# An eight-core language-model layer on Trainium2: P loaded first, the opening transfers split over two queues and spread behind the gathers, P summed by two additions, and new orders of the work on three engines

## The chip, the cores and the metric

The kernel runs on all 8 cores of one Trainium2 chip. Each core takes two of the 16 sequences of 128 tokens; nothing passes between the cores. The metric is the device time in microseconds (us) of the slowest core, and the median over runs is what is compared.

## What is computed

The reference looks up 128-element embeddings, lifts them to 512 columns with P, adds a gated linear-attention block on the layer-normed result, and adds a feed-forward block whose weights are stored as 4-bit codes with a scale for each 32 of them:

```python
h = emb(x) @ P.T                                   # E[token_ids], P is 512 x 128
proj = layernorm(h) @ w_in.T                       # q, k, v, a, g, 512 columns each
q = q * rsqrt(mean(q*q per head) + eps);  k = tanh(k);  a = clip(sigmoid(a + 2), 0.6, 0.9995)
state[s] = a[s] * state[s-1] + k[s]*v[s]           # per chunk written with cumprod and cumsum
h = h + (sigmoid(g) * (q * memory) + (1 - sigmoid(g)) * v) @ w_out.T
gate, up = layernorm(h) @ Wg.T, layernorm(h) @ Wu.T   # Wg, Wu, Wd dequantized, 4096 wide
h = h + (gelu(gate) * up) @ Wd.T
```

## The kernel before

The program is written by hand, one list of instructions for each engine, with semaphores between them. There is no scheduler: the order in each list is the order of the calls in the source. The tokens of a core are two tiles `t` of 128; the attention columns are two units `u` of 256. The kernel has three stretches.

**The opening.** SyncE (SP) starts the token ids, P and the first piece of w_in. TensorE turns a row of counts into a column, VectorE (DVE) makes the identity matrix and from the ids the row numbers (`rows`), and GpSimd (POOL) gathers the embedding rows of the two tiles with two indirect DMAs (line 263). TensorE turns P (line 600) and makes the mean of P over its 512 rows (line 603) from `p_sum`, a VectorE reduction (line 917); VectorE subtracts it (line 919), which gives `pc`, a P that already holds the layer norm's centring. `keep_warm` (line 464) is a matmul of zeros whose result nobody reads.

**The attention.** w_in comes in ten pieces of 512 KB. `fold(i)` (line 490) multiplies piece i with `pc`, eight matmuls in the profile's count; ScalarE (ACT) copies the product into one of 5 slots (`copy_wc`, line 321); `make_piece(i)` (line 498) multiplies it with the scaled and turned embeddings `embs_t`, and ScalarE takes the result out of PSUM (square, copy, sigmoid, tanh). `make_h` (line 472) makes h for the statistics of the first layer norm (lines 768, 769), from which `scale_emb` (lines 773, 775) makes the scaled embeddings, `turn_embs` (line 482) turns them and `copy_embs` (line 314) copies them. `open_sum` (line 478) puts h into the PSUM banks of the sum again, and `project` (line 530) adds the attention output once VectorE has given `y_ready`. On VectorE stand the two scans for each unit and the elementwise work between them (lines 781 to 847), mixed with the unpacking of the 4-bit codes (lines 692 to 704) and the work on their scales: the maxima (line 929), GpSimd's maximum over the partitions (line 274), the factors (lines 731 to 736), ScalarE's scaling to 16 bits (line 409) and the remainder (lines 741, 746). The scales in two parts are stored to memory and read back by GpSimd (lines 277, 257).

**The feed-forward.** TensorE does 16 steps of gate and up (line 551) and down (line 576) without a stop, fed by ScalarE's conversion of the codes (`convert`, line 299) and VectorE's multiplications with the scales (lines 717, 722). Its first steps are taken tile by tile: tile 0 first, with the turning of tile 1 (`turn_x2(1)`, line 538) between two of its groups of matmuls.

What sets the order of the transfers is SP's list. The second piece of w_in waits for `rows_ready`, that is for the row numbers; the scales (768 KB) wait for `pool_zero`, which GpSimd sets by a memset behind both gathers; all else up to the third group of codes is started as fast as the queue takes it:

```python
sp.wait_ge(rows_ready, 1)
load_w_in(1)
sp.wait_ge(pool_zero, 1)
sp.dma_start(flat(scales_sb), all_scales).then_inc(scales_in, 16)
load_w_in(2); load_packed(0); load_w_in(3); load_packed(1)
for j in range(4, N_PIECES):
    load_w_in(j)
sp.dma_start(flat(w_out_sb), w_out).then_inc(w_out_in, 16)
```

Of the kernel before, what the change touches and what calls it, by code (L numbers as in the profile page):

```python
# [61 lines left out]
WARM_FIRST, WARM_P = 6, 2  # L62
# [31 lines left out]
def lm_layer(nc, ids, table, p_rows, w_in, w_out, all_scales, packed, scale_parts, out):  # L94
    with ExitStack() as ctx:
# [53 lines left out]
        mean = sb("mean", [P, P], F32)  # L149
        p_sum = sb("p_sum", [P, P], F32)  # L150
# [54 lines left out]
        dve_step = sem("dve_step")  # L205
# [16 lines left out]
        def _(sp):  # L222
# [16 lines left out]
            load_w_in(2)  # L239
            load_packed(0)  # L240
            load_w_in(3)
            load_packed(1)
            for j in range(4, N_PIECES):
                load_w_in(j)
            sp.dma_start(flat(w_out_sb), w_out).then_inc(w_out_in, 16)
            for g in range(2, GROUPS):
                load_packed(g)
# [6 lines left out]
        def _(pool):  # L254
# [7 lines left out]
            for t in range(TT):  # L262
# [24 lines left out]
        def _(act):  # L287
# [102 lines left out]
            nc.scalar.dma_start(last_row[:, :], table[VOCAB - 1:VOCAB, :]).then_inc(last_in, 16)  # L390
            act.wait_ge(zeros_ready, 1)
            nc.scalar.activation(warm[:, 0:1], bias[:, 0:1], ACT.Sqrt)
            act.wait_ge(p_turned, 1)
            nc.scalar.activation(pt_sb, ps[:, PT_BANK, :], ACT.Copy).then_inc(pt_copied, 1)
            copy_wc(0)
            copy_emb(0)
            copy_emb(1)
            first_std(0)
            first_std(1)
            copy_wc(1)  # L400
# [3 lines left out]
            copy_wc(2)  # L404
            square(1)
            act.wait_ge(s_up_ready, 1)
            act.wait_ge(scales_in, 16)
            for m in range(MATS):
                nc.scalar.activation(parts_sb[:, 0, m, :], scales_sb[:, m, :], ACT.Copy, scale=s_up[:, m:m + 1])\
                    .then_inc(scales_scaled, 1)  # L410
            copy_wc(3)
            query(0)
            act.wait_ge(sum_made, UNITS)
            nc.scalar.activation(flat(rms[:, :, :]), ps[:, SUM_BANK, 0:UNITS * SUMS], ACT.Sqrt, bias=bias[:, 2:3],
                                 scale=1.0 / HEAD_DIM).then_inc(rms_ready, 1)
            query(1)
            copy_wc(4)
# [3 lines left out]
            copy_wc(5)  # L421
            key(0)
            value(0)
            convert(0, 0)
            copy_wc(6)
            decay(1)
            rates(1)
            copy_wc(7)
            key(1)
            value(1)  # L430
            copy_wc(8)
            copy_wc(9)
            nc.scalar.activation(sg[:, 0, :], piece(0, G), ACT.Sigmoid).then_inc(g_sig, 1)
            for t in range(TT):
                last_gate(t)
            convert(0, 1)
            nc.scalar.activation(warm[:, 2:3], bias[:, 0:1], ACT.Sqrt)
            second_std(0)
            second_norm(0)
            x2_high(0)  # L440
            convert(0, 2)
            convert(1, 0)
# [4 lines left out]
            for t in range(TT):  # L447
                copy_h(t)
            for s in range(STEPS):
                g = s // 2 + 1  # L450
                ffn_gelu(s)
                if s % 2 == 0 and g < GROUPS:
                    convert(g, 1)
                ffn_high(s)
                if s % 2 == 0 and g < GROUPS:
                    convert(g, 2)
# [4 lines left out]
        def _(pe):  # L461
# [122 lines left out]

            pe.wait_ge(ones_ready, 1)
# [5 lines left out]
            pe.wait_ge(zeros_ready, 1)  # L591
            keep_warm(WARM_FIRST)
# [466 lines left out]
```

## Time and profile before

| what | value |
|---|---|
| time, median of 3 runs | 184.78 us |
| the three runs | 184.26, 184.78, 210.07 us |
| the profiled execution, its own time | 184.83 us |
| its span, slowest core | 183.0 us |
| spans of the 8 cores | 181.0 to 183.0 us |
| TensorE matmul busy | 174.5 us, 95% of the span |
| TensorE weight load busy | 139.3 us, 76% |
| VectorE busy | 134.9 us, 74% |
| ScalarE busy | 89.6 us, 49% |
| GpSimd busy | 10.0 us, 5% |

The span runs from a core's first instruction to its last; 1.83 us of the profiled execution's time lie around it. Busy shares are means over three stretches with different limits, so what a wait costs is read from its own stretch. All times in the profile are counted from the start of the span of the core that is named.

### The profile page before, as it was taken

The page shows a single profiled execution, that of the slowest core. Times are in us where ns is not written, and L with a number is a line of the kernel's source. Part 1 is how long each engine was busy: PE and PEld are TensorE (multiplying, and loading weights), DVE is VectorE, ACT ScalarE, POOL GpSimd, SP SyncE. Part 2 cuts the span into 40 slices and gives each one's busy share as a digit, 9 for nine tenths or more (in the row PEclk, how much of TensorE's full clock was granted, in tenths as well). Part 3 has the DMA queues.
Part 4 walks back from the last instruction along what each step waited for, and adds up shares of the span by engine and source line. Part 5 has one row for each costly group of instructions (what it writes and reads, how often), then busy time and mean ns, then how long its engine had stood idle before and what let it go on. Part 6 is the DMA issues. An engine that isn't in the chain of part 4 may idle for free.

```text
span 183.0 us, 3239 instructions; the slowest of 8 cores (181.0 to 183.0 us)
## 1 busy us (share of the span) xinstructions
PE 174.5 (95%) x1356; PEld 139.3 (76%) x1356; DVE 134.9 (74%) x207; ACT 89.6 (49%) x110; POOL 10.0 (5%) x19
## 2 busy tenths in 40 slices
PE   6959999999888999999999999999999999999994
PEld 3526898885368997878878787787878878787762
DVE  5317989798797999999999779597787953603113
ACT  3112559738386964747717715653561574111200
POOL 3400110010000100101001001000100000000000
PEclk9987999999999999999999999999999999999999
DMA  4889999859000343602705500700510000000003
GB/s 47 272 232 314 334 354 337 345 144 205 0 5 0 77 98 90 164 8 90 172 0 137 126 0 0 175 0 0 140 36 0 0 4 0 0 4 0 0 4 115
DMA packets 4976, 18.43 MB, mean 101 GB/s; under 512 B 705, under 2 KB 962, under 8 KB 4834
## 3 DMA queue, kind: packets, MB, share of 16 engines
q1 hardware_dynamic: 3600, 11.01, 18.9%
q0 software_dynamic: 1360, 7.21, 16.0%
q8 instruction: 11, 0.18, 0.4%
q14 instruction: 3, 0.02, 0.0%
q10 hardware_dynamic: 2, 0.00, 0.0%
HBM read 16.91 MB, written 1.31 MB: 100 GB/s over the span
## 4 chain that ended last, share of the span: by engine, by line
PE 88%; DVE 6%; DMA 3%; issue 1%; POOL 1%; ACT 0%; DVEq 0%
PE ps L551 45%; PE ps L576 23%; PE ps L490 9%; PE ps L498 4%; DMA early<-table,rows 3%; PE ps L530 2%; PE ps L472 2%; DVE w L717 1%; DVE w L722 1%; PE ps L478 1%; PE ps L514 1%; DVE stats L860 1%; POOL early L263 1%; PE ps L505 0%; PE ps L523 0%
## 5 line engine op out<-in xcount | busy, mean ns | idle before, releaser
L551 PE MATMUL ps<-x2T,w 128*128 128x256 f16 (+1 forms) x480 | 43.5, 251 | 0.6 <-DVE w L722 0.6
L551 PE MATMUL ps<-x2T,early 128*128 128x256 f16 x384 | 43.2, 273 | 0.0
L551 PEld LDWEIGHTS ps<-x2T,w 128*128 128x128 f16 x480 | 39.0, 98 | 4.6 <-DVE w L722 0.8
L551 PEld LDWEIGHTS ps<-x2T,early 128*128 128x128 f16 x384 | 37.6, 98 | 4.4
L882 DVE SCALAR_TENSOR_TENSOR region<-region,undo,ps 128x512 f32<-128x512 f32 x16 | 12.0, 747 | 24.3 <-PE ps L551 24.3
L388 ACT ACTIVATE region<-region 128x512 f16<-128x512 f32 x16 | 10.1, 631 | 33.8 <-DVE region L882 33.8
L299 ACT ACTIVATE early<-codes 128x2048 f16<-128x2048 fp8e4 x12 | 22.7, 1895 | 0.0
L299 ACT ACTIVATE w<-codes 128x2048 f16<-128x2048 fp8e4 x12 | 22.7, 1902 | 0.0
L576 PE MATMUL ps<-w,region 128*128 128x256 f16 (+1 forms) x144 | 22.1, 308 | 0.0
L576 PE MATMUL ps<-early,region 128*128 128x256 f16 (+1 forms) x144 | 21.8, 308 | 0.0
L381 ACT ACTIVATE region<-ps,undo 128x512 f32<-128x512 f32 x16 | 10.9, 682 | 22.1 <-PE ps L551 22.1
L490 PE MATMUL ps<-early 128*128 128x256 f32 x80 | 19.2, 388 | 0.3 <-DVE early L919 0.3
L576 PEld LDWEIGHTS ps<-w,region 128*128 128x128 f16 x144 | 14.1, 98 | 6.7
L576 PEld LDWEIGHTS ps<-early,region 128*128 128x128 f16 x144 | 14.1, 98 | 6.8
L490 PEld LDWEIGHTS ps<-early 128*128 128x128 f32 x80 | 15.4, 196 | 3.8 <-issue 1.0
L717 DVE TENSOR_TENSOR w<-w,scl 128x2048 f16<-128x2048 f16 x12 | 14.6, 1220 | 0.1
L722 DVE TENSOR_TENSOR early<-early,scl 128x2048 f16<-128x2048 f16 x12 | 14.7, 1222 | 0.0
L717 DVE TENSOR_TENSOR early<-early,scl 128x2048 f16<-128x2048 f16 x12 | 14.7, 1222 | 0.0
L722 DVE TENSOR_TENSOR w<-w,scl 128x2048 f16<-128x2048 f16 x12 | 14.6, 1218 | 0.0
L888 DVE TENSOR_TENSOR region<-region 128x512 f16<-128x512 f32 x16 | 11.0, 688 | 1.4 <-ACT region L388 1.4
L257 POOL DMA_DIRECT2D scl<-scale_parts x8 | 4.1, 518 | 97.4 <-DVE w L722 65.1
L498 PE MATMUL ps<-embs_t,wc 128*128 128x256 f32 x36 | 8.8, 381 | 0.0
(124 smaller groups left out, 143.4 us busy)
## 6 DMA issues: line engine op xcount, KB each, us to landing
scl<-scale_parts POOLq DMA_DIRECT2D x8, 768.0 KB, 6.0
early<-w_in SPq DMA_DIRECT2D x10, 512.0 KB, 12.2
packed_sb<-packed SPq DMA_DIRECT2D x8, 384.0 KB, 9.2
w_out_sb<-w_out SPq DMA_DIRECT2D x1, 1024.0 KB, 19.7
w<-all_scales SPq DMA_DIRECT2D x1, 768.0 KB, 7.7
scale_parts<-w POOLq DMA_DIRECT2D x1, 768.0 KB, 9.3
early<-p_rows SPq DMA_DIRECT2D x1, 256.0 KB, 4.3
out<-h SPq DMA_DIRECT2D x1, 256.0 KB, 2.1
```

Of the source, the lines that this page charges most:

```text
L257: nc.gpsimd.dma_start(scl[:, g % 2].rearrange("p s m w -> p (s m w)"), src)\
L299: nc.scalar.activation(slots[g % SLOTS][:, 1, m], src, ACT.Copy, scale=CODE_UNIT)\
L381: nc.scalar.activation(th[:, s % 2, :], ps[:, GATE_BANK + 2 * (s % 2), :], ACT.Gelu_apprx_tanh, scale=undo[:, 0:1]).then_inc(gelu_done, 1)
L388: nc.scalar.activation(inter[:, s % INTER_SLOTS, 0, :], th[:, s % 2, :], ACT.Copy).then_inc(inter_hi, 1)
L490: last = nc.tensor.matmul(ps[:, FOLD_BANK + i % 2, 0:UCP], pc[:, kt, :], w_in_sb[:, i, kt, :], start=(kt == 0), stop=(kt == KT - 1))
L498: last = nc.tensor.matmul(dst, wc[:, i % WC_SLOTS, c * P:(c + 1) * P], embs_t[:, :].rearrange("p (t s) -> p t s", t=TT), start=True, stop= ...
L551: last = nc.tensor.matmul(ps[:, GATE_BANK + 2 * b + m, i * TOK + first:i * TOK + first + count], w[:, ws, m, kt // 2, at:at + P], x2T[:, x ...
L576: last = nc.tensor.matmul(ps[:, bank, 0:count], inter[:, b, xs, at:at + P], w[:, ws, 2, i, col:col + count], start=(s == 0 and i == 0 and ...
L717: V_.tensor_tensor(by_half(slots[g % SLOTS][:, 0, m]), by_half(slots[g % SLOTS][:, 1, m]), scl[:, g % 2, 0, m, :].unsqueeze(1).broadcast_t ...
L722: V_.tensor_tensor(low, low, scl[:, g % 2, 1, m, :].unsqueeze(1).broadcast_to([P, 4, GW]), ALU.mult)\
L882: V_.scalar_tensor_tensor(th[:, b, :], th[:, b, :], undo[:, 1:2], ps[:, GATE_BANK + 2 * b + 1, :], ALU.mult, ALU.mult).then_inc(inter_read ...
L888: V_.tensor_tensor(inter[:, i, 1, :], th[:, s % 2, :], inter[:, i, 0, :], ALU.subtract)\
```

## The change

The change touches the opening and the attention; the feed-forward keeps its orders but for ScalarE's first step.

- **Transfers.** SP starts P first, then the last row of the table, then w_in's second piece without a wait. ScalarE starts the ids and w_in's first piece. The third piece waits for a memset that now stands behind the first gather, the scales wait for GpSimd's first maximum over the partitions, which stands behind the second gather. The scales, once ahead of the third piece, now follow it; w_out stands ahead of the last three pieces.
- **The opening.** The zeros are made first, so TensorE starts with two matmuls of zeros, and three more follow the row numbers' matmuls (before: six and two, now five in all). The identity is made after the row numbers. P is summed by two additions, and its mean is made ahead of P's turning.
- **TensorE.** The first two folds follow each other, and six stand ahead of the first `make_piece` where three stood. One `open_sum` moves behind two projections.
- **ScalarE.** The scaling of the scales moves ahead of `copy_embs`; the conversions of the first two groups of codes move ahead (five of them stand before the feed-forward where four stood, and one more is done: none is left in the first step).
- **VectorE.** The maxima of the scales move ahead of the first statistics, the factors ahead of the scaled embeddings; the scans and elementwise steps of the two units are mixed otherwise; the second statistics of tile 1 move behind `scale_low(0, 1)`; the undo factors move to the end.

```diff
-WARM_FIRST, WARM_P = 6, 2
+WARM_FIRST, WARM_IDS = 2, 3
...
-            sp.dma_start(ids_sb[:, :], ids).then_inc(ids_in, 16)
             sp.dma_start(flat(p_sb), p_rows).then_inc(p_in, 16)
-            load_w_in(0)
-
-            sp.wait_ge(rows_ready, 1)
+            sp.dma_start(last_row[:, :], table[VOCAB - 1:VOCAB, :]).then_inc(last_in, 16)
             load_w_in(1)
+
             sp.wait_ge(pool_zero, 1)
+            load_w_in(2)
+
+            sp.wait_ge(pool_zero, 2)
             sp.dma_start(flat(scales_sb), all_scales).then_inc(scales_in, 16)
...
+            gather(0)
             nc.gpsimd.memset(gmax[:, :], 0.0).then_inc(pool_zero, 1)
+            gather(1)
...
+            nc.scalar.dma_start(ids_sb[:, :], ids).then_inc(ids_in, 16)
+            nc.scalar.dma_start(flat(w_in_sb[:, 0]), w_in[0]).then_inc(w_in_in[0], 16)
...
             first_std(1)
-            copy_wc(1)
+            copy_wc(3)
+            split_scales()
             copy_embs(0)
             copy_embs(1)
...
-            V_.tensor_reduce(p_sum[:, :], p_sb.rearrange("p k e -> p e k"), AX_X, ALU.add).then_inc(p_summed, 1)
+            own.run(V_.tensor_tensor(p_pairs[:, :, :], p_sb[:, 0:2, :], p_sb[:, 2:4, :], ALU.add))
+            V_.tensor_tensor(p_sum[:, :], p_pairs[:, 0, :], p_pairs[:, 1, :], ALU.add).then_inc(p_summed, 1)
...
             second_stats(1)
             second_variance(1)
-            scale_low(0, 1)
             norm_factors(1)
```

The transfers that SP starts, before (`early` holds w_in's pieces of 128x1024 and P of 128x512, `w` the scales, `packed_sb` the codes):

```order
L231 DMA ids_sb<-ids 128x2
L232 DMA early<-p_rows 128x512
L224 DMA early<-w_in 128x1024
L224 DMA early<-w_in 128x1024 [waits rows_ready]
L238 DMA w<-all_scales 128x1536 [waits pool_zero]
L224 DMA early<-w_in 128x1024
L229 DMA packed_sb<-packed 128x3072
```

And the same place after the change:

```order
L232 DMA early<-p_rows 128x512
L233 DMA last_row<-table 1x128
L225 DMA early<-w_in 128x1024
L225 DMA early<-w_in 128x1024 [waits pool_zero]
L240 DMA w<-all_scales 128x1536 [waits pool_zero]
L225 DMA early<-w_in 128x1024 x2
L230 DMA packed_sb<-packed 128x3072
```

The first piece has left this list, the second has lost its wait, and the scales stand behind the third piece.

TensorE from the first fold to the first pieces, before (`early` to `ps` of 128x256 is a fold, `emb_t` is make_h, `embs_t` is make_piece):

```order
L490 MATMUL ps<-early 128x256 [waits w_in_in0,pc_ready]
L490 MATMUL ps<-early 128x256 x3
L468 MATMUL ps<-ident,early 128x128 [waits emb_ready]
L468 MATMUL ps<-ident,early 128x128 [waits emb_ready,pt_copied]
L472 MATMUL ps<-early,emb_t 128x512 [waits emb_copied] x2
L490 MATMUL ps<-early 128x256 [waits w_in_in1]
L490 MATMUL ps<-early 128x256 x3
L482 MATMUL ps<-ident,early 128x128 [waits embs_ready] x2
L490 MATMUL ps<-early 128x256 [waits wc_copied,w_in_in2]
L490 MATMUL ps<-early 128x256 x3
L498 MATMUL ps<-embs_t,wc 128x2x128 [waits wc_copied,embs_copied]
```

And after, from the second fold on:

```order
L511 MATMUL ps<-early 128x256 [waits w_in_in1]
L511 MATMUL ps<-early 128x256 x3
L489 MATMUL ps<-ident,early 128x128 [waits emb_ready]
L511 MATMUL ps<-early 128x256 [waits wc_copied,w_in_in2]
L511 MATMUL ps<-early 128x256 x3
L489 MATMUL ps<-ident,early 128x128 [waits emb_ready,pt_copied]
L493 MATMUL ps<-early,emb_t 128x512 [waits emb_copied] x2
L511 MATMUL ps<-early 128x256 [waits wc_copied,w_in_in3]
L511 MATMUL ps<-early 128x256 [waits wc_copied,w_in_in4]
L503 MATMUL ps<-ident,early 128x128 [waits embs_ready] x2
L511 MATMUL ps<-early 128x256 [waits wc_copied,w_in_in5]
L519 MATMUL ps<-embs_t,wc 128x2x128 [waits wc_copied,embs_copied]
```

(The rows of a fold's other matmuls are left out from the fourth fold on.) Three folds have moved ahead of the first piece, and no turning of an embedding stands ahead of the second fold any more.

ScalarE behind the second of the first norm's roots, after the change:

```order
L334 ACTIVATE rstd<-mv,bias 128x1 [waits var_ready]
L329 ACTIVATE wc<-ps 128x256 [waits wc_made]
L402 ACTIVATE w<-w,s_up 128x512 [waits scales_in,s_up_ready]
L402 ACTIVATE w<-w,s_up 128x512 x2
L322 ACTIVATE embs_t<-ps 128x128 [waits embs_turned] x2
L338 ACTIVATE region<-ps 128x512 [waits piece_made]
```

Before, the copies of the scaled embeddings (`embs_t`) came straight behind one `wc` copy, and the three scalings (`w<-w,s_up`) stood four instructions further on, behind both squares.

## Rows read from the trace of the kernel before

**Rows 1.** The cores' spans and mean granted TensorE clock, two of eight

```profile
core 1: 182.1 us, clock 1.000
core 4: 183.0 us, clock 0.991
```

**Rows 2.** Core 4, chain that ended last: start us, us, what

```profile
5.70 5.91 DMA early<-table,rows
...
12.38 3.00 PE ps L472 x4
...
19.46 1.73 PE ps L498 x8
...
42.88 1.72 PE ps L478 x4
44.59 3.52 PE ps L530 x8
...
56.64 1.51 PE ps L551 x24
58.16 0.46 PE ps L538 x4
```

**Rows 3.** Core 4, one stretch: us, busy by engine, PEclk, DMA share, GB/s

```profile
13.00:14.00 1.00, 1.00 (x2) 0.37 (x2) 0.30 (x1) 0.00 (x0) 0.00 (x0) 0.50 0.94 307
```

**Rows 4.** Core 1, chain that ended last

```profile
7.65 0.85 PE ps L464 x2
8.50 3.45 PE ps L490 x8
...
12.58 1.98 PE ps L472 x4
...
16.74 1.74 PE ps L490 x8
18.48 1.73 PE ps L498 x8
```

**Rows 5.** Core 4, timeline, DMA issues of SP: start us, us, what

```profile
1.64 2.60 SPq L224 DMA_DIRECT2D early<-w_in  x2
...
6.82 0.33 SPq L238 DMA_DIRECT2D w<-all_scales  x1
...
7.20 0.43 SPq L224 DMA_DIRECT2D early<-w_in  x1
```

**Rows 6.** Core 4, DMA issues of short stretches: KB, us from issue to landing

```profile
early<-w_in SPq DMA_DIRECT2D x1, 512.0 KB, 5.2
...
early<-w_in SPq DMA_DIRECT2D x1, 512.0 KB, 5.4
...
w<-all_scales SPq DMA_DIRECT2D x1, 768.0 KB, 7.7
...
early<-w_in SPq DMA_DIRECT2D x1, 512.0 KB, 8.6
```

**Rows 7.** Core 4, two stretches, columns as in rows 3

```profile
15.00:20.00 5.00, 5.00 (x23) 4.17 (x22) 4.49 (x10) 1.01 (x4) 0.80 (x1) 0.89 1.02 323
20.00:25.00 5.00, 5.00 (x32) 4.56 (x30) 4.35 (x15) 4.05 (x8) 0.00 (x0) 1.00 1.01 344
```

**Rows 8.** Core 4, timeline: start us, us, engine, line, operation, [idle before, releaser]

```profile
5.52 1.03 DVE L917 TENSOR_REDUCE p_sum<-early 128x128 f32<-128x512 f32 x1 [1.32 <-DMA early<-p_rows]
...
17.09 1.75 DVE L929 TENSOR_REDUCE pmax<-w 128x3 f32<-128x1536 f32 x1
...
17.83 0.44 ACT L314 ACTIVATE embs_t<-ps 128x128 f32<-128x128 f32 x2
...
20.96 0.17 DVE L736 TENSOR_SCALAR s_up<-s_w 128x3 f32<-128x3 f32 x1
...
21.72 1.94 ACT L409 ACTIVATE w<-w,s_up 128x512 f16<-128x512 f32 x3
...
39.53 0.42 DVE L812 TENSOR_TENSOR region<-region 128x256 f32<-128x256 f32 x1
...
48.14 0.70 DVE L860 BATCH_NORM_STATS2 stats<-ps 128x6 f32<-128x512 f32 x1 [1.01 <-PE ps L530]
```

More of the change, by code:

```diff
@@ L261, in _, with gather @@
             pool.wait_ge(rows_ready, 1)
-            for t in range(TT):
+            def gather(t):
                 nc.gpsimd.indirect_dma_start(
@@ L403, in _ @@
             square(0)
-            copy_wc(2)
+            query(0)
+            copy_wc(4)
             square(1)
[L406 to L415, printed above, removed]
             query(1)
-            copy_wc(4)
+            query_rms()
+            copy_wc(5)
             nc.scalar.activation(warm[:, 1:2], bias[:, 0:1], ACT.Sigmoid)
@@ L420, in _ @@
             rates(0)
-            copy_wc(5)
             key(0)
             value(0)
+            copy_wc(6)
             convert(0, 0)
-            copy_wc(6)
-            decay(1)
             rates(1)
             copy_wc(7)
+            decay(1)
+            copy_wc(8)
             key(1)
             value(1)
-            copy_wc(8)
+            convert(0, 1)
             copy_wc(9)
[L433 to L436, printed above, removed]
+            first_gate()
+            last_gate(0)
+            last_gate(1)
             nc.scalar.activation(warm[:, 2:3], bias[:, 0:1], ACT.Sqrt)
+            convert(0, 2)
+            convert(1, 0)
             second_std(0)
@@ L440, in _ @@
             x2_high(0)
[L441 to L442 removed]
+            convert(1, 1)
+            convert(1, 2)
             second_std(1)
@@ L446, in _ @@
             nc.scalar.activation(warm[:, 3:4], bias[:, 0:1], ACT.Gelu_apprx_tanh)
-            for t in range(TT):
-                copy_h(t)
+            copy_h(0)
+            copy_h(1)
+            act.wait_ge(undo_ready, 1)
             for s in range(STEPS):
@@ L596, in _ @@
                              start=True, stop=True).then_inc(last_spread, 1)
+            pe.wait_ge(p_summed, 1)
+            nc.tensor.matmul(ps[:, MEAN_BANK, 0:P], mean[:, :], p_sum[:, :], start=True, stop=True)\
+                .then_inc(mean_made, 1)
+            pe.wait_ge(p_in, 16)
             pe.wait_ge(ident_ready, 1)
-            pe.wait_ge(p_in, 16)
             for kt in range(KT):
@@ L601, in _ @@
             last.then_inc(p_turned, 1)
-            pe.wait_ge(p_summed, 1)
-            nc.tensor.matmul(ps[:, MEAN_BANK, 0:P], mean[:, :], p_sum[:, :], start=True, stop=True)\
-                .then_inc(mean_made, 1)
-            keep_warm(WARM_P)
             pe.wait_ge(pc_ready, 1)
             fold(0)
+            fold(1)
             turn_emb(0)
+            fold(2)
             pe.wait_ge(pt_copied, 1)
@@ L649, in _ @@
             make_last_piece(1)
-            for t in range(TT):
-                open_sum(t)
+            open_sum(0)
             pe.wait_ge(w_out_in, 16)
@@ L656, in _ @@
             project(1, 0).then_inc(attn_made, 1)
+            open_sum(1)
             project(0, 1)
@@ L897, in _ @@
             V_.memset(mean[:, :], 1.0 / D).then_inc(ones_ready, 1)
-            V_.memset(zeros[:, :], 0.0).then_inc(zeros_ready, 1)
-            dve.wait_ge(iota_turned, 1)
-            own.run(V_.tensor_tensor(ident[:, :], iota[:, :], ps[:, IOTA_BANK, 0:P], ALU.is_equal))
+            for i, value in enumerate((2.0, LN_EPS, RMS_EPS, LN_EPS * 2.0 ** (-2 * X_EXP))):
+                last = V_.memset(bias[:, i:i + 1], value)
+            last.then_inc(bias_ready, 1)
             dve.wait_ge(ids_in, 16)
```

108 lines of the change are left out of this document (66 added, 42 removed).

## The prediction

> **What bounds the kernel now.** I read the spans of the cores first, then the chain of waits on the slowest core and on an ordinary one, then the DMA issues with their landings and the timeline of the opening. All eight spans lie within 2 us; core 4 is the slowest at 183.0, core 1 stands for the ordinary ones at 182.1 [rows 1]. Behind `turn_x2(1)` at 58.16 us TensorE runs to the end of core 4 without a stop [rows 2], so the last 183.0 - 58.16 = 124.8 us hang on nothing but the moment at which that point is reached. From the first `make_piece` (19.46) on TensorE is nearly as full: it waits only around the projections. So I follow three points: where the first fold starts, where the pieces start, and where `turn_x2(1)` starts.
>
> On core 4 the opening hangs on the second gather, 5.91 us from its start to its landing; behind it TensorE had stood still, its clock fell to 0.50 of full, which is 1.2 GHz [rows 3], and `make_h` took 3.00 us where core 1 took 1.98 [rows 2, 4]. On core 1 no gather is on the chain: it is TensorE's own list, and its first fold took 3.45 us where a later one took 1.74 [rows 4], so it ran at 1.2 GHz too. The pieces start at 18.48 there.
>
> **The change, part by part.** *P and its sum.* The reduction took 1.03 us; of the two additions the first has the shape of the 0.42 us row, the second is smaller, so together at most 0.84 [rows 8], 0.2 to 0.4 saved. With P started 0.4 us earlier, its mean made ahead of its turning and no `keep_warm` pair (0.85 us [rows 4]) ahead of the first fold, VectorE and TensorE would be ready for it at about 7.0 where core 1 was at 8.50. What is late next is the first piece. Before it landed 1.64 + 5.2 = 6.84 us, alone behind P; the second, started at about 3.9, landed at 9.3 [rows 5, 6]. Now both are under way at once from two queues. The trace of before shows no such pair. From below the first piece lands at 6.9, from above with the second at 9.3 less the earlier start of P, 8.9. I take 7.8, since neither queue should get more than half.
>
> The Trainium skill speaks against this edit (DMA: Bandwidth & Descriptors, section Issuing engines are not separate DMA queues): transfers started by different engines run on the same 16 DMA engines and interleave, so a second issuer saves issue time only. No row of before has two such queues at work. By it the first fold waits for a share of the second piece as well; the sum from rows for that is the third rival.
>
> *The first two folds.* On core 1 the clock rose near the end of the first fold, by its length of 3.45 us close to 12 us [rows 4]. I take 12.2 for the rise, a little later, since less stands ahead of the folds now. From 7.8 to 12.2 TensorE does half of 4.4, 2.2 us' worth; both folds are 3.46 us' worth, so they end at 12.2 + 1.26 = 13.5. Both gathers (11.6 on core 4) have landed by then, so core 4's stop and its second slow stretch go.
>
> *To the first piece.* From 13.5: one turning and a fold 1.9, `make_h` twice 1.9 (0.44 us each matmul by core 1's 1.98 for four, less a wait), two folds 3.5: 20.8; two turnings 0.35: 21.1. The sixth fold then needs piece 5 of w_in. Ahead of and with the third piece 2,560 KB were started before, and the same 2,560 KB now (P, three pieces, scales); it landed at 7.20 + 8.6 = 15.8 [rows 5, 6]. Up to piece 5 come three pieces and one group of codes more, 1,920 KB or 1.97 MB, which at 323 to 344 GB/s [rows 7] takes 5.9 us: 21.7. The fold ends at 21.7 + 1.7 = 23.4, take 23.5. That many folds done, core 4 was before at 19.46 + 3 x 1.73 = 24.65, core 1 at 23.67 [rows 2, 4]. Gain 1.15 and 0.2. Piece 5's landing also caps it: had the clock risen at once, the folds would still end near 23.4 on core 4.
>
> *The scales.* They land last of those 2,560 KB now, at 15.8 where they landed at 6.82 + 7.7 = 14.5 [rows 5, 6]. Queued behind ScalarE's wait for their factors are `copy_embs` and so every piece. The chain: maxima 1.75 to 17.6; both first statistics, free by then on VectorE, to about 19.5; five short instructions 1.0; ScalarE's three scalings 1.94; the copies 0.44 [rows 8]: 23.0. The pieces start at 23.5, so this costs nothing, by 0.5 us only. It is the first rival.
>
> *From the first piece to `turn_x2(1)`.* Before 58.16 - 19.46 - 5.19 = 33.51 us on core 4, without the three folds. TensorE's work there is the same. Of its waits one of 1.0 before the turning of tile 0 is partly filled by the `open_sum` that moved there (half of 1.72, 0.86), and the wait for the second up weights (0.64 us) goes, as `scale_low(0, 1)` no longer stands behind the second statistics, 0.7 us [rows 2, 8]. New are a wait of 0.55 for the last `copy_wc`, which is now straight behind its fold, and 0.4 for tile 1's norm, whose statistics moved back. On VectorE the list from the scales' landing to `y_ready` is about 27.5 us long and full, so it gives the projections their start at about 43.3 to 44, where TensorE arrives at 23.5 + 19.5 = 43.0: up to 1.0 lost. Gains of 0.9 and 0.6 against 0.55, 0.4 and 0.5 come to nothing: 33.5, with 32.8 to 34.5 as ends.
>
> *Not on the chain.* The earlier codes' conversions run in ScalarE's idle time, the undo factors ahead of the feed-forward cost VectorE 0.5 us with tile 1's first matmuls as cover, and the wait that they give ScalarE ends before the first gelu. If the cover is gone they cost those 0.5 us. In the feed-forward nothing changes.
>
> **The sum.** `turn_x2(1)` at 23.5 + 33.5 = 57.0 on a core like core 4. Of eight cores one will have a later rise of the clock or slower memory; I add 0.5. The span is 57.5 + 124.8 = 182.3, and with the 1.83 us around it 184.1. Against the profiled execution's 184.83 that is -0.7; that execution is as good as the median, 184.78.
>
> **The rivals.** *First, slower: the scales.* The mechanism is ScalarE's list, with the scaling ahead of `copy_embs`. Its price is nothing up to a landing of 16.3 us and one for one beyond; VectorE's full list up to `y_ready` moves with it. It beats the gain once the scales land after 17.5. For it: the last queued of 2,560 KB, and two queues beside GpSimd's gathers. Against: the same bytes as before. At a landing of 18.3 the pieces start at 25.5 and the time is 184.1 + 2.0 = 186.1.
>
> *Second: the clock stays low.* Five matmuls of zeros for eight, and a wait of some us ahead of the first fold. If both folds run wholly at 1.2 GHz they end at 7.8 + 6.9 = 14.7, and the sixth at 24.0: 184.6; if the third does too, 185.5. For it: core 4's 0.50 behind a wait [rows 3]. Against: after 7.8 the folds follow each other. The Trainium skill says the same of a TensorE that has been idle for too long (TensorE: Matmul & The Clock Gate, Part 1: the idle state runs at 1.2 GHz); core 4's `make_h` at 3.00 us agrees [rows 2].
>
> *Third: the two queues share the bytes so that piece 0 lands with piece 1.* First fold at 8.9: both end at 14.0, the sixth at 23.5 to 23.7, 184.2.
>
> *Fourth, a larger gain.* Memory as on the fastest core, with piece 5 at 20 and a VectorE that keeps up: pieces at 22, no new waits, 182.4. Over 2% (181.1) would need 3.7 us from the stretch before 58.16. TensorE's own list does not hold that much: even full clock from 7.8 on gives 11.3 + 7.3 + 0.35 + 1.7 = 20.7, and piece 5 forbids it.
>
> *That the change does not do what it says:* the two additions and the earlier P are overtaken by piece 0's landing, which my sum has already.
>
> **How the numbers follow.** The forecast of 184.1 with its own range of 183.2 to 185.0 gets 0.50; the scales 0.17 (185 to 188); the clock 0.14 (184.6 to 185.5); the shared queue 0.08 (184.2); the larger gain 0.11 (181.5 to 183.2). A range from 182.3 to 186.3 leaves out half of the larger gain and a third of the scales' rival, with a little of what I did not think of. A measurement of this kernel can tell about 2% from no change. Faster by over that is the far end of the larger gain, 0.05; slower (188.5) the far end of the scales', 0.05; the rest, 0.90, lies within.
>
> **What would show it.** Right: the first fold starts at 7.5 to 8.2, released by the first piece; it and the second last 5 to 6.5 us together; the scales land near 16; the sixth fold starts near 21.7 and waits for its piece on the slower cores; the first `make_piece` starts at 23 to 24; `turn_x2(1)` at 56.3 to 57.5; and behind it the same 124.8 us. Wrong: `make_piece` released by ScalarE's copy of the scaled embeddings, which is the scales' rival; a first fold past 8.8; a third fold longer than 2 us; projections that wait over 1 us for VectorE; or a stop in the feed-forward.

## The result, and the profile after

| | before | after |
|---|---|---|
| time, median | 196.67 us (4 runs: 184.26, 184.78, 208.55, 210.07) | 210.99 us (4 runs: 210.92 to 211.21) |
| ratio | | 1.1453, 95% interval 1.1377 to 1.1528 |
| the profiled execution, its own time | 184.83 us | 210.92 us |
| its span, slowest core | 183.0 us | 209.1 us |
| VectorE / ScalarE busy, slowest core | 134.9 / 89.6 us | 134.8 / 89.8 us |

Against before's two executions near 184.5 us the kernel is slower by 14.5%, where 184.1 us was forecast; the medians of all executions, 210.99 and 196.67 us, are 7.3% apart. Ratios here compare executions in which neither half of the chip (a die: cores 0 to 3 or 4 to 7) lay over 1% behind the other at a lower clock, while medians and counts take in every execution.

The cores' spans and mean granted clock, after; [rows 1] has two of them before:

```profile
core 0: 183.4 us, clock 1.000
core 1: 183.8 us, clock 1.000
core 2: 209.0 us, clock 0.857
core 3: 209.1 us, clock 0.856
core 4: 183.9 us, clock 1.000
core 5: 181.4 us, clock 0.998
core 6: 183.4 us, clock 1.000
core 7: 184.4 us, clock 1.000
```

Six cores stand near where before's stood, at 181.4 to 184.4 us, with a median of 183.6 where before's eight had 182.0. Two stand 25 us later, and they are a pair with a clock of 0.857 on the mean. In all six executions whose cores are on record one or more of the pairs (0,1), (2,3), (4,5), (6,7) looked like this, now one pair and now another, up to all four: 28 of 48 cores at 207.4 to 209.7 us, the other 20 at 181.4 to 185.6.

Core 2 in stretches (us, busy time of PE, PEld, DVE, ACT, POOL, then granted clock, DMA share, GB/s), and core 0 in one of the same stretches:

```profile
25.00:30.00 5.00, 5.00 (x33) 4.61 (x32) 5.00 (x9) 3.78 (x8) 0.62 (x1) 1.00 0.98 312
30.00:35.00 5.00, 4.47 (x22) 3.65 (x20) 3.08 (x7) 4.99 (x9) 0.00 (x0) 0.92 1.02 359
35.00:40.00 5.00, 4.96 (x21) 4.26 (x22) 3.45 (x7) 1.95 (x5) 1.08 (x2) 0.81 0.82 203
60.00:100.00 40.00, 40.00 (x362) 32.89 (x361) 35.37 (x47) 21.34 (x23) 1.54 (x3) 0.81 0.31 80
100.00:140.00 40.00, 40.00 (x283) 30.54 (x281) 27.50 (x34) 16.47 (x15) 1.02 (x2) 0.81 0.20 50
```

```profile
60.00:100.00 40.00, 40.00 (x394) 34.12 (x391) 39.93 (x52) 22.32 (x24) 1.68 (x4) 1.00 0.38 95
```

The granted clock is the third number from the right; the first count, (x362) on core 2, is that of the matmuls. From 60 to 100 us TensorE is busy without a stop on both cores, and core 2 gets 362 matmuls into the 40 us where core 0 gets 394, at a granted clock of 0.81. That is neither of the two levels that [rows 3] and its neighbours showed. The clock fell at 33 us, ahead of the feed-forward, and came back at 193 us in the middle of it. The chain of core 2 shows both ends (start us, us, what):

```profile
62.37 14.18 PE ps L572 x168
...
79.69 6.30 PE ps L572 x48
86.00 3.15 PE ps L597 x18
...
193.08 5.24 PE ps L572 x48
198.32 7.83 PE ps L597 x54
```

The same 48 matmuls took 6.30 us and later 5.24, 1.20 times as long. From 62.37, the end of `turn_x2(1)`, to about 193 us that is 130.6 x (1 - 1/1.20) = 21.8 us. Core 2 needed 209.0 - 62.37 = 146.6 us behind that point where core 0 needed 124.6, so 22.0 more, and the sum closes. Core 0 had reached that point at 58.84, 3.5 us ahead: 0.5 us of them stood already at the ninth fold (35.04 against 34.52), the other 3.0 came behind it at the lower clock.

What the undisturbed cores did is told by core 0, TensorE's timeline (start us, us, engine line op, names, [idle before, releaser]):

```profile
7.89 5.38 PE L511 MATMUL ps<-early 128*128 128x256 f32 x16
...
16.77 3.62 PE L511 MATMUL ps<-early 128*128 128x256 f32 x16
...
21.38 1.99 PE L511 MATMUL ps<-early 128*128 128x256 f32 x8 [0.77 <-DMA early<-w_in]
23.21 2.75 PE L519 MATMUL ps<-embs_t,wc 128*128 128x256 f32 x12
...
34.52 1.99 PE L511 MATMUL ps<-early 128*128 128x256 f32 x8 [1.16 <-DMA early<-w_in]
...
42.61 1.16 PE L526 MATMUL ps<-embs_t,wc 128*128 128x128 f32 x8 [0.47 <-ACT wc L329]
...
51.17 0.66 PE L559 MATMUL ps<-ident,xn 128*128 128x128 f32 x4 [0.28 <-ACT xn L373]
...
58.18 0.66 PE L559 MATMUL ps<-ident,xn 128*128 128x128 f32 x4 [0.61 <-ACT xn L373]
```

The first two folds are one block of 5.38 us from 7.89 on; core 1's first fold alone had taken 3.45 [rows 4]. The sixth fold (21.38) and the ninth (34.52) waited for their pieces of w_in. turn_x2(1) came at 58.18, as on core 4 before [rows 2], and behind its end lay 183.4 - 58.84 = 124.6 us, as there (124.4). So a core with full clock lost its time, if any, ahead of that point: on the six of them the starts of turn_x2(1) run from 56.3 to 59.3 us.

The scales on core 0, from VectorE's and ScalarE's timelines (the start of the first maximum, the scalings, the copies), and the two transfers at issue (KB, us to landing):

```profile
14.04 1.75 DVE L791 TENSOR_REDUCE pmax<-w 128x3 f32<-128x1536 f32 x1 [1.67 <-DMA w<-all_scales]
```

```profile
18.98 1.94 ACT L402 ACTIVATE w<-w,s_up 128x512 f16<-128x512 f32 x3
20.82 0.43 ACT L322 ACTIVATE embs_t<-ps 128x128 f32<-128x128 f32 x2
```

```profile
w<-all_scales SPq DMA_DIRECT2D x1, 768.0 KB, 5.7
...
ids_sb<-ids ACTq DMA_DIRECT2D x1, 1.0 KB, 3.2
```

They landed at 8.31 + 5.7 = 14.0 us, and the copies that every piece needs were over at 21.3, 2 us before the first piece. Core 0 had them first: on the eight cores the first maximum started between 14.0 and 16.4 us, with a median of 16.0, and the copies were over 1.3 to 2.0 us before the first piece.

### The profile page after: what moved, and what is told of

It is laid out like the page before. It is cut to its first block, busy times and chain, and to the rows that moved or that the text cites. A ratio compares the mean times of both kernels' runs of the same rounds, so it can differ in the third digit from the quotient of the medians.

```text
span 209.1 us, 3234 instructions; the slowest of 8 cores (181.4 to 209.1 us)
## 1 busy us (share of the span) xinstructions
PE 201.1 (96%) x1353; PEld 153.1 (73%) x1353; DVE 134.8 (64%) x208; ACT 89.8 (43%) x110; POOL 8.9 (4%) x19
## 4 chain that ended last, share of the span: by engine, by line
PE 87%; DMA 8%; POOL 1%; SPq 1%; DVE 1%; issue 1%; ACT 0%; POOLq 0%
PE ps L572 48%; PE ps L597 23%; DMA early<-w_in 6%; PE ps L511 5%; PE ps L519 4%; PE ps L551 4%; DMA ids_sb<-ids 2%; POOL early L268 1%; PE ps L499 1%; PE ps L535 1%; PE ps L526 1%; PE ps L559 1%; PE ps L544 1%; SPq L225 0%; DVE h L1025 0%
## 5 line engine op out<-in xcount | busy, mean ns | idle before, releaser
L572 PE MATMUL ps<-x2T,w 128*128 128x256 f16 (+1 forms) x480 | 51.6, 279 | 0.0
L572 PE MATMUL ps<-x2T,early 128*128 128x256 f16 x384 | 50.7, 301 | 0.0
L572 PEld LDWEIGHTS ps<-x2T,w 128*128 128x128 f16 x480 | 44.0, 109 | 7.2 <-issue 0.7
L572 PEld LDWEIGHTS ps<-x2T,early 128*128 128x128 f16 x384 | 41.3, 107 | 8.1
L597 PE MATMUL ps<-w,region 128*128 128x256 f16 (+1 forms) x144 | 26.6, 349 | 0.0
L597 PE MATMUL ps<-early,region 128*128 128x256 f16 (+1 forms) x144 | 24.6, 333 | 0.0
L511 PE MATMUL ps<-early 128*128 128x256 f32 x80 | 21.1, 419 | 2.3 <-DMA early<-w_in 2.3
L307 ACT ACTIVATE early<-codes 128x2048 f16<-128x2048 fp8e4 x12 | 22.7, 1895 | 0.0
L597 PEld LDWEIGHTS ps<-w,region 128*128 128x128 f16 x144 | 15.7, 109 | 9.5 <-issue 7.4
L597 PEld LDWEIGHTS ps<-early,region 128*128 128x128 f16 x144 | 15.1, 105 | 8.5 <-issue 4.6
L511 PEld LDWEIGHTS ps<-early 128*128 128x128 f32 x80 | 16.4, 210 | 6.3 <-DMA early<-w_in 3.4
## 6 DMA issues: line engine op xcount, KB each, us to landing
early<-w_in SPq DMA_DIRECT2D x9, 512.0 KB, 12.6
```

The lines of the kernel that those rows point to most:

```text
L307: nc.scalar.activation(slots[g % SLOTS][:, 1, m], src, ACT.Copy, scale=CODE_UNIT)\
L511: last = nc.tensor.matmul(ps[:, FOLD_BANK + i % 2, 0:UCP], pc[:, kt, :], w_in_sb[:, i, kt, :], start=(kt == 0), stop=(kt == KT - 1))
L572: last = nc.tensor.matmul(ps[:, GATE_BANK + 2 * b + m, i * TOK + first:i * TOK + first + count], w[:, ws, m, kt // 2, at:at + P], x2T[:, x ...
L597: last = nc.tensor.matmul(ps[:, bank, 0:count], inter[:, b, xs, at:at + P], w[:, ws, 2, i, col:col + count], start=(s == 0 and i == 0 and ...
```

## The experiments

18 runs of ten different kernels were made, on five chips (which of them, if any, gave the result is not known). Theory K: the new program draws the hold of 160 us everywhere. Its rival, theory C: the hold belongs to the chip that the result was taken on. Theory L in the first four texts asks which part of the program draws it. Beside that stood the question what each part of the change does where no such hold comes.

**The parts, put into the kernel before.** b0 is before itself. b1 has the new list of transfers (the diff's blocks on SP's list and on the gathers, and ScalarE's two transfers), b2 the new opening (matmuls of zeros, identity, P's sum, mean ahead of the turning), b3 the new sequences on the engines with before's transfers and opening.

> The kernel before, unchanged, for the spans and granted clocks of all its cores in every run. Theory L (the clock limit is drawn by the kernel's own load early in the run): few pairs of cores at a granted clock of 0.86, at most a third of them, and the others at 181 to 183 us; runs at 184 to 185 us or, with one pair or more limited, 208 to 211. Theory C (the limit comes from the chip and the moment, whatever the kernel): the same share of limited pairs as in the other three kernels of this set, more than half, and a median near 210.

> The kernel before with the transfers of after alone (P first, ids and piece 0 from ScalarE, piece 2 and the scales behind one gather each, w_out ahead of pieces 7 to 9). Theory L with the transfers as the cause: more than half of the pairs of cores limited to 0.86, median 210 to 212. Theory L with another part as the cause: as the kernel before, unlimited cores at 182 to 186 us (the ids land 1.5 us late behind the first piece, as in the trace of after). Theory C: the same share as the copy of before.

> The kernel before with the opening of after alone (zeros first, two and three matmuls of zeros for six and two, identity behind the row numbers, P summed by two additions, its mean ahead of its turning). Theory L with the opening as the cause: more than half of the pairs limited, median 210 to 212. With another part as the cause: as before, unlimited cores at 180.5 to 183 us. Theory C: the same share as the copy of before.

> The kernel after with the transfers and the opening of before, so that only the new orders on TensorE, VectorE and ScalarE behind the first fold are left. Theory L with the sequences as the cause (six folds ahead of the first piece, all engines full together between 15 and 35 us): more than half of the pairs limited, median 210 to 212. With another part as the cause: as before, unlimited cores at 181 to 185 us. Theory C: the same share as the copy of before.

| kernel | median us | ratio to before |
|---|---|---|
| b0, before itself | 187.94 | 1.0016 (0.9985 to 1.0047) |
| b1, transfers | 188.32 | 1.0041 (1.0015 to 1.0067) |
| b2, opening | 187.16 | 0.9965 (0.9939 to 0.9990) |
| b3, sequences | 189.75 | 1.0114 (1.0066 to 1.0163) |

Before itself takes 187.9 us on this chip, 3 us more than in the result. The profile of b0 says why, core 0 in stretches:

```profile
15.00:20.00 5.00, 4.98 (x25) 4.12 (x24) 4.79 (x15) 2.00 (x7) 0.80 (x1) 1.00 0.98 322
20.00:25.00 5.00, 5.00 (x29) 4.58 (x28) 4.66 (x11) 3.25 (x7) 0.00 (x0) 0.84 0.98 325
25.00:30.00 5.00, 5.00 (x21) 4.23 (x20) 3.77 (x9) 3.52 (x8) 1.22 (x1) 0.81 1.00 343
30.00:35.00 5.00, 5.00 (x23) 4.25 (x22) 2.53 (x5) 3.54 (x7) 0.00 (x0) 0.81 0.98 364
35.00:40.00 5.00, 5.00 (x26) 4.37 (x25) 4.68 (x9) 2.71 (x5) 1.12 (x2) 0.97 0.69 175
```

The same 0.81, for some 15 us on cores 0 to 3, and in two or three shorter pieces on cores 4 to 7. So there is a short hold as well; over b0's executions cores with it stood at a median of 184.4 us, the few without at 181.1, a price of 3.3. Within it the clock can fall further. On cores 3, 5 and 6 it stood at 0.50 for about 3 us, though TensorE did not stop, and these are the slowest three, at 185.7 to 186.9 us where the others took 183.7 to 184.4. Core 3:

```profile
25.00:28.00 3.00, 3.00 (x9) 2.38 (x9) 3.00 (x7) 0.78 (x2) 1.22 (x1) 0.50 1.05 318
```

Among the matmuls just before stand 16 of only 4 columns (`head_mask`, line 514), at 0.81; whether they bring the fall was not tested.

Of executions over 200 us, b0 and b1 had none in 12 each, b2 one in 12, b3 none in 7, and before 2 in 29. But these three are of another kind than the result's: all four cores of one die were slow, at mean clocks of 0.82 to 0.91, where the result had pairs at 0.856. So on this chip neither the parts nor before had the pairs' hold, and what theory L and theory C expected, one part or all kernels near 210 us, did not come. The sequences alone cost 1.1%: they want six pieces ahead of the first product, and these still come in the old order, so that b3's third fold waits 1.4 to 3.9 us for its piece.

**The whole, and the whole less one part.** a0 is after itself, a1 after with before's transfers, a2 after with before's opening:

```diff
a1:
+            sp.dma_start(ids_sb[:, :], ids).then_inc(ids_in, 16)
             sp.dma_start(flat(p_sb), p_rows).then_inc(p_in, 16)
-            sp.dma_start(last_row[:, :], table[VOCAB - 1:VOCAB, :]).then_inc(last_in, 16)
-            load_w_in(1)
+            load_w_in(0)
+            sp.wait_ge(rows_ready, 1)
+            load_w_in(1)
...
a2:
-WARM_FIRST, WARM_IDS = 2, 3
+WARM_FIRST, WARM_P = 6, 2
...
+            V_.tensor_reduce(p_sum[:, :], p_sb.rearrange("p k e -> p e k"), AX_X, ALU.add).then_inc(p_summed, 1)
```

> The kernel after, unchanged, beside the kernel before on one chip. Theory C (whether and how long the clock is held at 0.81 belongs to the chip and the moment): here most cores are held for some us only, granted clocks 0.97 to 1.0, spans 183 to 189 us, and the time is 188 to 191 us, 0.5 to 2% over the kernel before. Theory K (the new program itself brings the long hold of 160 us): clocks of 0.86 on at least one pair of cores in nearly every run, median 210 to 212 us, while the kernel before beside it stays at its own level.

> The kernel after with the transfers of before (starts, queues and waits); new opening and new orders stay. Theory C: spans like those of the copy of after, 1 us less if the late ids (3.2 to 3.5 us for 1.8) and the late pieces were what its unlimited cores lost: 187 to 189.5 us. Theory K with the transfers as the cause: the long hold is gone here and there in the copy of after. Theory K with the sequences as the cause: median 210 to 212 here too.

> The kernel after with the opening of before (six and two matmuls of zeros, identity first, P summed by the reduction, its mean behind its turning); new transfers and new orders stay. Theory C: 0.3 to 1.5 us over the copy of after, 188.5 to 191.5 us, as the opening alone took 0.7 us off the kernel before. Theory K with the opening (earlier start of dense fp32 matmuls) as the cause: the long hold is gone here and there in the copy of after.

| kernel | median us | ratio to before |
|---|---|---|
| a0, after itself | 187.73 | 0.9972 (0.9934 to 1.0010) |
| a1, old transfers | 189.51 | 1.0023 (0.9957 to 1.0090) |
| a2, old opening | 188.08 | 0.9966 (0.9938 to 0.9995) |

After itself had no long hold in 11 executions. Theory K fell as it was put: the program does not draw the hold everywhere. Its ratio of 0.9972 is not clear of 1. One of a2's 11 executions and two of a1's were over 200 us, with a whole die slow as in b2 (in one of a1's the other die as well); before had none in 27. The profile of a0 shows cores beside each other with and without a short hold:

```profile
core 3: 183.5 us, clock 0.992
core 4: 182.3 us, clock 1.000
...
core 6: 186.0 us, clock 0.979
```

On this chip none of 216 cores of before escaped the hold; 16 of 88 of after did, at a median of 182.7 us. The mean span was 184.31 against 185.17. The mean granted clock of all cores was 0.987 for after and 0.977 for before. So here the gain is fewer and shorter holds, not work that ends earlier.

**The ninth fold's wait.** Theory W: the 1.16 us wait for piece 8 comes from w_out's 1 MB ahead of it, and 0.5 to 1.5 us are to be had. c1 puts w_out behind the last three pieces. c2 aims at the row numbers, which came later since the ids landed later: ids at the head of SP's list, the table's last row from ScalarE. c3 has both edits.

```diff
c1:
-            sp.dma_start(flat(w_out_sb), w_out).then_inc(w_out_in, 16)
             load_w_in(7)
             load_w_in(8)
             load_w_in(9)
+            sp.dma_start(flat(w_out_sb), w_out).then_inc(w_out_in, 16)
c2:
+            sp.dma_start(ids_sb[:, :], ids).then_inc(ids_in, 16)
             sp.dma_start(flat(p_sb), p_rows).then_inc(p_in, 16)
-            sp.dma_start(last_row[:, :], table[VOCAB - 1:VOCAB, :]).then_inc(last_in, 16)
...
-            nc.scalar.dma_start(ids_sb[:, :], ids).then_inc(ids_in, 16)
+            nc.scalar.dma_start(last_row[:, :], table[VOCAB - 1:VOCAB, :]).then_inc(last_in, 16)
```

> The kernel after once more, unchanged, as the other three's measure and as a second look at how its clock is held. Theory C (chip and moment): if this chip gives no long holds to the kernel before, none or few here, and a ratio to before of 0.99 to 1.01. Theory K (the program brings them): 210 to 212 us again.

> The kernel after with w_out's load moved back behind the last three pieces of w_in. Theory W (the cores that run at full clock lose 1 to 3 us before the ninth fold, which waits for a piece that w_out's 1 MB stands ahead of): the ninth fold starts 1 to 2 us earlier in the profile, at 33 to 34 us, unlimited cores have spans 0.7 to 2 us shorter than the copy of after, and the time falls by 0.5 to 1.5 us. Rival D (VectorE's list gives the projections their start in any case): the ninth fold starts earlier but turn_x2(1) does not, and the spans stay within 0.4 us.

> The kernel after with the ids back at the head of SP's list and the last row back at ScalarE (piece 0 stays with ScalarE). Theory I (the ids land 1.4 us late only because P is started beside them in the other queue): ids landed near 2.5 us, rows ready near 3.9, scales started at 7.0 for 8.2 to 8.6, and T0 (the first make_piece) up to 1 us earlier where the pieces' landing sets it: 0 to 1 us off the time. Rival: the ids' lateness is off the chain, as the sixth fold hangs on bytes, not on starts: T0 within 0.3 us, the time within 0.3%.

> Both of these edits together. Theories W and I: 1 to 2.5 us below the copy of after, and the best of the four. Rival: as the better one of the two.

| kernel | median us | ratio to before |
|---|---|---|
| c0, after itself | 188.02 | 0.9942 (0.9913 to 0.9972) |
| c1, w_out last | 187.93 | 0.9957 (0.9929 to 0.9986) |
| c2, ids first | 188.81 | 0.9983 (0.9953 to 1.0013) |
| c3, both | 189.18 | 1.0009 (0.9982 to 1.0036) |

c1's wait is gone, as the chain of its core 2 shows, where the ninth fold (35.29) follows the piece before it without a stop:

```profile
31.40 3.45 PE ps L511 x16
34.85 0.44 PE ps L544 x4
35.29 1.73 PE ps L511 x8
```

The time did not move by 0.5 us, so theory W fell for the kernel. On this chip short holds make most cores late at the ninth fold by themselves: in c0's profile, with w_out still ahead, none of the eight cores waited for the piece either. The cores without a hold say little: 12 of c1 had a median of 182.7 us, 10 of c0 one of 183.0. Theory W had asked for 0.7 to 2 us of them, and the rival for at most 0.4. On a chip like that of the result it was not tried. c2 was 0.4% slower than c0, which neither of its theories expected, and the chain of its core 0 shows what came late:

```profile
1.17 6.69 DMA early<-p_rows
```

P, 256 KB, landed 6.7 us after its start with the ids ahead of it, where after's landed in 3.1; over the cores it took 4.7 to 7.0 us, and 2.9 to 3.4 in c0. The ids came about 1.5 us earlier (1.8 us after their start), and the first folds started at 8.3 to 10.6 us instead of about 8. c3, with both edits, was the slowest of the four. In this set before, c1 and c3 had one execution each over 200 us, with a whole die slow.

**One more chip.**

> The kernel after, a third time, in a set of its own, to see whether the chip that it meets decides on the long hold. Theory C: the answer depends on the chip alone: where the kernel before runs in part at full clock and 184 to 185 us, cores of after fall to 0.86 for 160 us and the time is 209 to 212; where the kernel before is at 187 to 189 us with clocks of 0.97 to 0.99, after is at 187 to 189 too, 0.3 to 0.6% below it. Theory K (the program brings the long holds everywhere): 210 to 212 us, which two sets have spoken against.

On this third chip: 187.40 us, ratio 0.9968 (0.9928 to 1.0009), no long hold in 10 executions of it or 11 of before, which took 187.92 us.

**A chip like that of the result.** Up to here before had stood at 187.9 to 188.95 us, and the result's 184.26 had not come again. Two copies ran side by side on a fourth chip:

> A copy of the kernel after, to be met on another chip. If the hold of 160 us at 13/16 of the clock comes with the chip and not with the program, it shows here only where the kernel before and its copy show it too, and the median is 187 to 188.5 us otherwise, 0.994 to 0.998 of the kernel before. If the program draws it on a chip whose kernel before has cores that are never limited (span near 181 us, clock 1.0 on most cores), most executions here stand at 205 to 212 us while those of the kernel before stand at 184 to 189 us.

> A copy of the kernel before on the same chip, as the rival's control. By both theories 0.997 to 1.003 of the kernel before; its share of executions over 200 us is that of the chip alone, and if e0_after's is larger by more than one execution in four, the program has a part in it.

| kernel | median us | executions with the long hold |
|---|---|---|
| before | 184.18 | 0 of 11 |
| e1, before itself | 184.13, ratio 0.9998 (0.9969 to 1.0026) | 0 of 6 |
| e0, after itself | 210.78 (185.66 to 211.14) | 7 of 8 |

This chip gives before its full clock, and after the long hold. The cores of e0:

```profile
core 1: 184.2 us, clock 0.999
core 2: 207.5 us, clock 0.856
core 3: 207.8 us, clock 0.855
core 4: 183.3 us, clock 1.000
```

and those of e1, all between 181.3 and 182.2:

```profile
core 1: 181.7 us, clock 0.999
core 2: 181.3 us, clock 1.000
core 3: 181.7 us, clock 0.998
core 4: 182.1 us, clock 1.000
```

So the rival, that the hold belongs to the chip alone, fell too: 7 of 8 against 0 of 17 on one chip is the program's doing. All seven have the result's form, pairs of cores at 0.855 to 0.857, in five of them with the other pair of the same die at full clock. After took the hold here and not on the two chips where it had run before, so the chip has a part as well. Nor does it take this program everywhere: before itself had 208.55 and 210.07 us in two of its four executions of the result. Their cores are not on record, so whether that was the same hold is open. The hold began at 32.5 us here, 33 us in the result.

**Which part draws it.** f1, f2 and f3 are b1, b2 and b3 again, f4 is a2 (new transfers and new sequences, old opening).

> The kernel before with the new transfers alone, on one more chip. If the transfers draw the long hold (memory and TensorE busy together), its executions on a chip like that of e0_after stand near 210 us; if they do not, near 184.5 us there, 1.000 to 1.006 of the kernel before. On a chip that limits every core shortly, near 188 us either way.

> The kernel before with the new opening alone. If what draws the long hold is the earlier and steadier start of the folds, its executions on a chip like that of e0_after stand near 210 us; otherwise near 183.5 us there, 0.994 to 1.000 of the kernel before.

> The kernel before with the new sequences alone. If they draw the long hold, since they put the stretch with most matmuls and the full ScalarE at 25 to 35 us on every core, its executions on a chip like that of e0_after stand near 210 us in at least half the cases; otherwise near 186.5 us there, 1.008 to 1.016 of the kernel before.

> The kernel after with the old opening: new transfers and new sequences together. If the sequences, or the sequences and the transfers together, draw the long hold, its executions on a chip like that of e0_after stand near 210 us as e0_after's do (7 of 8); if the opening is needed for it, near 184 to 186 us there. On a chip that limits every core shortly, 0.994 to 0.999 of the kernel before.

The four met a fifth chip, on which before behaves as on the fourth: 184.13 us, no long hold in 17.

| kernel | without the hold, ratio to before | pairs held | whole die slow |
|---|---|---|---|
| f1, transfers | 1.0086 (1.0057 to 1.0115) | 0 of 6 | 0 |
| f2, opening | 0.9988 (0.9968 to 1.0008) | 0 of 12 | 1 |
| f3, sequences | 1.0226 (1.0178 to 1.0275) | 1 of 6 | 0 |
| f4, transfers and sequences | 1.0112 (1.0075 to 1.0149) | 2 of 6 | 0 |

The hold in at least half of the executions, which one theory expected of f3, did not come, and f4's 2 of 6 is not e0's 7 of 8 either. The core records tell more than the counts of long executions. f2's one (216.13 us) had all four cores of a die at 0.82 to 0.84, like those of other kernels above. The three of f3 and f4 had the result's form, one pair each at 0.850 to 0.857. So the pairs' hold came on this chip only with the new sequences, in 3 of 12 executions, and in none of the 35 without them. That points to the sequences as what opens the way to it, though three events are few, and 1 or 2 of 6 differ little from each other. The whole was measured on another chip than these four, so whether the opening is what takes 2 of 6 to 7 of 8 is open.

The ratios do answer another question, what the change is worth where the clock stays up: e0's one execution without a hold was 185.66 us, 1.008 of before on its chip, and over all its executions the cores without one stood at a median of 183.5 us where before's stood at 181.8. Sequences cost 2.3% alone and 1.1% with the transfers made for them. The transfers alone cost 0.9%; both cost more than was expected of them.

## Why the prediction was wrong

**The step that failed** is "behind `turn_x2(1)` the same 124.8 us", with "in the feed-forward nothing changes". The order of the work there did not change, and on cores with full clock the stretch did not either (124.6 on core 0). But on a pair of cores it took 146.6 us (209.0 - 62.37). The prediction knew the clock as two levels, 1.2 GHz behind a standstill and 2.4 GHz otherwise, and asked for each fold which it ran at. It had no rival in which a core that never stops is slowed down. The times of before had the sign of it: 210.07 us, 25 above the other two. The prediction took the median for the kernel and passed over the outlier, though the question what makes an execution of this kernel take 210 us was worth a rival: a mechanism with its price in the table.

A rule of the Trainium skill is about this third value (TensorE: Matmul & The Clock Gate, Part 1: The HAM clock gate, the note on the peak-current limiter): once a third core of a die runs dense matmuls, the whole die goes to 13/16 of its clock, 1.95 GHz, and stays there while the load lasts. The value agrees, 0.81 in every hold whose trace was read. The rest agrees in part. All eight cores of before did the same matmuls, yet on two chips it kept a mean clock of 0.999 or more on 237 of 272 cores and had the long hold in none of 34 executions. The result's hold fell on pairs of cores and left others of the same die at 1.00 (cores 0 and 1 beside 2 and 3). It ended under full load, at 193 us, and the short ones after at most 15 us. The ten executions in which all four cores of a die were slow are nearer to the rule. By the rule every version would have been slow in the same way, and the change worth nothing.

The forecast without the hold was off as well, by less. It put the change at -0.7 us. On the one chip with full clock on which the whole change ran it is +1.5, by its single execution without a hold (185.66 against 184.18). By its steps:

- *The first folds.* Right. 7.8 to 8.4 us for the start, 7.8 forecast; both ended at 12.6 to 14.2, core 0 at 13.2, 13.5 forecast. P's sum took 0.42 + 0.29 us. The third rival, a first fold at 8.9 for two queues that share the bytes, did not come.
- *To the first piece.* The mechanism was right, the sixth fold waited for piece 5, and the size was off: forecast 21.7 and 23.5 for fold and piece, measured 20.9 to 23.1 and 22.7 to 25.0, the median of the eight cores 24.3. The term that was too small is the landing. The ids landed after 3.2 to 3.8 us where before's had landed after 1.8, for they now run beside P and w_in from another queue (with the ids back at the head of SP's list they landed after 1.8 us in c2). So the row numbers came 1.0 to 1.6 us later, and the scales were started at 8.2 to 8.8 us, 6.82 before [rows 5]. And on core 0 memory gave 307 and 315 GB/s in the two stretches for which the forecast used core 4's 323 and 344 [rows 7], and core 4 itself 282 and 323:

```profile
15.00:20.00 5.00, 5.00 (x21) 3.66 (x20) 4.40 (x16) 2.44 (x7) 0.37 (x1) 1.00 1.01 307
20.00:25.00 5.00, 4.23 (x21) 3.49 (x20) 4.96 (x9) 1.97 (x6) 0.62 (x1) 1.00 1.01 315
```

- *The scales.* Right: 15.8 forecast, a median of 16.0 measured, 14.0 on core 0. The first rival did not come, and even at a landing of 16.4 us the copies were over 1.3 us before the first piece.
- *From the first piece to turn_x2(1).* 33.5 forecast, 33.6 to 35.0 measured on the six cores with full clock, a median of 33.9. The waits for `copy_wc` (0.47 for 0.55) and for tile 1's norm (0.61 for 0.4) came as put; the wait at the projections (0.5) did not. Left out was the ninth fold's wait for its piece, 1.16 us on core 0, 1.05 on core 7 and none on the other four: the prediction looked at pieces 0 to 5 and not at those behind w_out. From the ninth fold's start on, core 5 and core 0 need nearly the same time to turn_x2(1), 23.6 and 23.7 us.
- *Where a chip holds most cores for a short time* the change stood at 0.9942 to 0.9972 of before in three sets, clear of 1 in one of them. That is the size and sign of the forecast, but by luck: the mechanism is another one, fewer cores held, and for a shorter time.

**What stays open**: what in the new program draws the pairs' hold on the one kind of chip, and fewer short holds on the other. The new sequences were in every kernel seen with the pairs' hold in its core records, but no run changed the load at 25 to 35 us by itself. Open too is why f4's count is below e0's, the opening or the chip.

## What to carry to other kernels

- This kernel, with TensorE 95% busy on all cores, had a clock that depended on the chip and on the program. In one like it, read the granted clock of every core of every execution first, and count the executions at each level, and by which cores were held together. Here 0.8% more time at full clock became 14.5%.
- An outlier in the times of before is a rival with its price given. It needs a row in the prediction before any microsecond of the opening does.
- When pieces of a weight set the pace, follow every piece to its consumer, those behind a large transfer of another kind too.

## What the runs showed of the hardware

- A third level of the granted clock, 0.81, in holds of two kinds: from about 33 us for 160 us, on pairs of cores, and from 16 to 28 us on for some 3 to 15 us, on pairs or on all cores, at times with a second one behind it. 48 matmuls took 6.30 us for 5.24 meanwhile, 1.20 times as long, a little less than 1/0.81 = 1.23. The price was 25 us and about 3. In some short holds a stretch of about 3 us at 0.50 followed on a stretch with 16 matmuls of 4 columns, with TensorE busy throughout (b0, core 3).
- Besides these, ten executions of six kernels, before among them, had all four cores of a die at mean clocks of 0.82 to 0.91, in one of them with the other die slow too, and took 203 to 217 us. None of them was traced.
- Chips differ in it. On two of five, before ran at a mean clock of 0.999 or more on 237 of 272 cores; on another, on 0 of 472.
- A transfer of 1 KB from ScalarE's queue beside 256 KB from SP's took 3.2 to 3.8 us, from SP's ahead of them 1.8 on most cores. With it ahead on SP's queue, P was started at 1.17 us for 0.74, just before w_in's first piece on ScalarE's queue (1.28), and took 4.7 to 7.0 us instead of 3.0 to 3.6.
